# All 24 head groups in one stream, with each batch's other work in beats inside the other batch's groups

### Which function is being tuned?

```python
x = x + attn_a(layernorm(x))      # A: window of 128 keys; gate between it and a latent attention
x = x + ffn(layernorm(x))         # F0
x = x + attn_b(layernorm(x))      # B: 16 heads of 64 channels, 64x64 scores over 1024 tokens
x = x + ffn(layernorm(x))         # F1

def ffn(x):                       # S = 1024 here, B = 2
    x = x + attn(rmsnorm(x, n1_w), qkv_w, o_w)
    x = x + moe(rmsnorm(x, n2_w), gate_w, up_w, down_w)
    return x
def attn(x, qkv_w, o_w):          # 16 heads of 8, causal softmax
    a = einsum('bhqd,bhkd->bhqk', q, k) * hd ** -0.5
    a = softmax(where(mask, -1e9, a), axis=-1)
    return einsum('bhqk,bhkd->bhqd', a, v)... @ o_w.T
def moe(x, gate_w, up_w, down_w): # 8 gates, the top 2; 512 hidden units
    gp = softmax(xf @ gate_w.T); ew, _ = top_k(gp, 2)
    ew = ew / (sum(ew) + 1e-9)
    return (silu(xf @ up_w.T) @ down_w.T) * sum(ew)
```

### What does the change do?

The three cores become one list of 24 groups, walked by every engine in the same order (`Table`). The work between the cores is cut into beats, one short piece each on the engines concerned, and the beats of one batch are laid into the groups of the other batch; those of the last batch of F1 come after the last group. A beat takes a PSUM pair of 1024 columns from the same ring of two as the row maxima (of four in the tail). The stores of queries and keys, and the loads, are split by halves of the sequence. ScalarE's square roots of the norms become an integer guess and three Newton steps on VectorE; its Silu becomes an exp on ScalarE with an addition, a reciprocal and a product on VectorE; the hidden units lie in pv_t instead of probs. The set-up before the first core stays.

```diff
+AFTER_A = HEADS + [("own", 0), ("add", 0), ("sum", 0), ("diff", 0), ("gate", 0), ("mix", 0), ("turn_o", 0), ("pause", 0),
+                   ("out", 0)]
+QKV = [("stats", 0), ("stats", 1), ("root", 0), ("root", 1), ("norm", 0), ("norm", 1), ("turn", 0), ("pause", 0),
+       ("qk", 0), ("split", 0), ("v", 0), ("split", 1), ("store", 0), ("qk", 1), ("split", 2), ("split", 3), ("store", 1)]
+AFTER_F = HEADS + [("turn_o", 0), ("pause", 0), ("proj", 0), ("zstats", 0), ("zstats", 1), ("zroot", 0), ("znorm", 0),
+                   ("znorm", 1), ("turn_2", 0), ("pause", 0), ("gates", 0), ("up", 0), ("top", 0), ("up", 1), ("silu", 0),
+                   ("up", 2), ("silu", 1), ("weights", 0), ("up", 3), ("silu", 2), ("weights", 1), ("silu", 3)
+                   ] + [("down", i) for i in range(2 * TPC)]
...
+        windows = [(HALF + 0.12, GROUPS - 1.25, side("a", 0, AFTER_A) + side("q0", 0, QKV)),
+                   (GROUPS + 0.12, GROUPS + HALF - 1.1, side("a", 1, AFTER_A) + side("q0", 1, QKV)),
+                   (GROUPS + HALF + 0.12, 2 * GROUPS - 1.1,
+                    side("f0", 0, AFTER_F) + side("b", 0, CHANNEL) + side("q1", 0, QKV)),
+                   (2 * GROUPS + 0.12, 2 * GROUPS + HALF - 1.1,
+                    side("f0", 1, AFTER_F) + side("b", 1, CHANNEL) + side("q1", 1, QKV)),
+                   (2 * GROUPS + HALF + 0.12, 3 * GROUPS - 0.3, side("f1", 0, AFTER_F))]
+        table = Table([PLAN_A] * GROUPS + [PLAN_F] * 2 * GROUPS, windows, side("f1", 1, AFTER_F))
...
+            for g in range(ALL):
+                for k in range(table.plans[g].ns):
+                    to = table.next(g, k)
+                    for m in range(table.rounds(g, k)):
+                        for entry in table.entries(g, k, m):
+                            if entry[0] == "max":
+                                pe_max(pe, entry[1], entry[2])
+                            elif entry[0] == "side":
+                                pe_side(pe, *entry[1:])
+                        if m == ST_RING:
+                            pe_values(pe, g, k)
+                        if m < table.tiles_next(g, k):
+                            pe_score(pe, to[0], to[1], m)
...
-                    nc.scalar.activation(PR[:, c % 2 * G + f, :], bank, ACT.Silu).then_inc(s_aempty, 1)
+                nc.scalar.activation(hidden(b, i), bank[:, :], ACT.Exp, scale=-1.0).then_inc(s_upe, 1)
+                nc.scalar.copy(XU[:, i % 2, :], bank[:, :]).then_inc(s_sact, 1)
...
+                    h = hidden(b, i)
+                    link(v.tensor_scalar(h, h, 1.0, None, ALU.add))
+                    link(v.reciprocal(h, h))
+                    v.tensor_tensor(h, h, XU[:, i % 2, :], ALU.mult).then_inc(s_silu, 1)
...
+            def inverse_root(dst, of):
+
+                y, t, vv = root_y[:, :], root_t[:, :], root_v[:, :]
+                link(v.tensor_copy(vv, of))
+                link(v.tensor_scalar(t.bitcast(I32), vv.bitcast(I32), 1, None, ALU.logical_shift_right))
+                link(v.tensor_scalar(y.bitcast(I32), t.bitcast(I32), -1.0, float(0x5F3759DF), ALU.mult, ALU.add))
+                for n in range(3):
+                    link(v.scalar_tensor_tensor(out=t, in0=y, scalar=-0.5, in1=y, op0=ALU.mult, op1=ALU.mult))
+                    link(v.tensor_tensor(t, t, vv, ALU.mult))
+                    last = v.scalar_tensor_tensor(out=dst if n == 2 else y, in0=t, scalar=1.5, in1=y, op0=ALU.add, op1=ALU.mult)
+                    if n < 2:
+                        link(last)
+                return last
```

More of the change, by code:

```diff
@@ L112, in core_plan @@
     plan.cleared = [k for k, s in enumerate(steps) if s[6] is not None]
-    LAG = 0.11
     plan.alone = plan.second + (1 if local else 4)
     plan.chunk = sum(s[0] == 0 for s in steps)
[L117 to L144, removed]
+    plan.cols = [s[3] for s in steps]
+    plan.weight = [m[3] * len(m[1]) for m in maxes]
     plan.k_half = max(k for k, s in enumerate(steps) if s[0] == 0 or s[1] < TPB // 2)
@@ new lines, with __init__, entries, rounds @@
+class Table:
+    def __init__(self, plans, windows, tail):
+        self.plans = plans
+        self.groups = len(plans)
+        self.tile0 = [sum(p.nt for p in plans[:g]) for g in range(self.groups + 1)]
+        self.step0 = [sum(p.ns for p in plans[:g]) for g in range(self.groups + 1)]
+        points = [(g, k, m, g + (sum(p.cols[:k]) + p.cols[k] * m / len(p.tiles[k])) / sum(p.cols))
+                  for g, p in enumerate(plans) for k in range(p.ns) for m in range(len(p.tiles[k]))]
+        c_a = sum(plans[0].cols[:plans[0].chunk - 1]) / sum(plans[0].cols)
+        items = []
+        for g, p in enumerate(plans):
+            first = p.alone if g == 0 else 0
+            t0 = 0.0 if g == 0 else c_a if g == 1 else g - 1 + LAG
+            t1 = c_a - 1e-6 if g == 0 else g + LAG
+            done, total = 0, sum(p.weight[first:])
+            for e in range(first, p.nm):
+                items.append((t0 + (t1 - t0) * done / total, ("max", g, e)))
+                done += p.weight[e]
+        for t0, t1, beats in windows:
+            for n, beat in enumerate(beats):
+                together = beat[4] % TPC if beat[3] == "down" else 0
+                items.append((t0 + (t1 - t0) * (n - together + 0.5) / len(beats) + 1e-9 * together, beat))
+        for g in range(self.groups):
+            p = plans[g]
+            if g > 1:
+                items.append((g - 2 + sum(p.cols[:p.k_half + 1]) / sum(p.cols) + 0.05, ("load", g, 0)))
+                items.append((g - 1 + 0.01, ("load", g, 1)))
+        items.sort(key=lambda i: i[0])
+        self.at, self.pre, self.tail = {}, [("max", 0, e) for e in range(plans[0].alone)], tail
+        here = 0
+        for t, entry in items:
+            if entry[0] == "side" and entry[3] == "down" and entry[4] % TPC:
+                here += 1
+            while here + 1 < len(points) and points[here + 1][3] <= t:
+                here += 1
+            self.at.setdefault(points[here][:3], []).append(entry)
+        order = self.pre + [e for p in points for e in self.at.get(p[:3], [])]
+        self.slot, self.owner, self.fills, self.frees = {}, [], {}, {}
+        count = {"act": 0, "dve": 0}
+        for entry in order + tail:
+            side = entry[0] == "side"
+            if entry[0] == "load" or side and (entry[3] not in SLOT_USERS or entry[3] == "down" and entry[4] % TPC):
+                continue
+            self.slot[entry] = len(self.owner)
+            self.owner.append(entry)
+            if side:
+                self.fills[entry] = len(self.fills) + 1
+                count[SLOT_USERS[entry[3]]] += 1
+                self.frees[entry] = count[SLOT_USERS[entry[3]]]
+        self.first_tail = min([self.slot[e] for e in tail if e in self.slot])
+        self.bank, self.prev, last = [], [], {}
+        for n in range(len(self.owner)):
+            bank = n % 2 if n < self.first_tail else (n - self.first_tail) % 4
+            self.bank.append(bank)
+            self.prev.append(last.get(bank))
+            last[bank] = n
+    def entries(self, g, k, m):
+        return self.at.get((g, k, m), [])
+    def rounds(self, g, k):
+        return max(len(self.plans[g].tiles[k]), self.tiles_next(g, k))
+    def tiles_next(self, g, k):
+        to = self.next(g, k)
+        return len(self.plans[to[0]].tiles[to[1]]) if to else 0
+    def next(self, g, k):
+        if k + 1 < self.plans[g].ns:
+            return g, k + 1
+        return (g + 1, 0) if g + 1 < self.groups else None
@@ L151, in span, with side @@
+def side(stage, b, beats):
+    return [("side", stage, b) + beat for beat in beats]
 def span(at, n):
@@ new lines, in program, with core, layer_start, tile_count @@
+        table = Table([PLAN_A] * GROUPS + [PLAN_F] * 2 * GROUPS, windows, side("f1", 1, AFTER_F))
+        def core(g):
+            return (sa, sf[0], sf[1])[g // GROUPS]
+        def layer_start(g):
+            return g // GROUPS * GROUPS
+        def tile_count(n):
+            g = max(g for g in range(ALL) if table.tile0[g] <= n)
+            return g, n - table.tile0[layer_start(g)] + 1
+        def wait_exp(eng, n):
+            g, count = tile_count(n)
+            eng.wait_ge(core(g).exp, count)
@@ new lines, in wait_scores, with wait_pv, wait_evac, wait_rows @@
+        def wait_scores(eng, n):
+            g, count = tile_count(n)
+            eng.wait_ge(core(g).sfull, count)
+        def wait_pv(eng, n):
+            g = max(g for g in range(ALL) if table.step0[g] <= n)
+            eng.wait_ge(core(g).pvstep, n - table.step0[layer_start(g)] + 1)
+        def wait_evac(eng, n):
+            eng.wait_ge(core(n // 2).evac, n - 2 * layer_start(n // 2) + 1)
+        def wait_rows(eng, g, half):
+            eng.wait_ge(core(g).rows[half], (g % GROUPS + 1) * QUADS * 16)
@@ new lines, in wait_max_read, with key, wait_side_read, claim @@
+        def wait_max_read(eng, g, e):
```

(163 more changed lines are left out.)

1084 lines of the change are left out of this document (526 added, 558 removed).

### Where does the old version spend its time?

The page is one execution under the profiler, slowest core; times in us unless marked ns, Lnnn a source line. Parts: engine busy times, 40 slices in busy tenths (PEclk is TensorE's granted clock), DMA queues, the critical chain, the costliest instruction groups (busy, mean ns, idle before and its releaser), DMA issues.

```text
span 1031.0 us, 16676 instructions
## 1 busy us (share of the span) xinstructions
PE 870.2 (84%) x6413; PEld 460.4 (45%) x6413; DVE 697.6 (68%) x1272; ACT 520.8 (51%) x1017; POOL 239.2 (23%) x332
## 2 busy tenths in 40 slices
PE   1797888887357799999999899486789999999988
PEld 0486455554233333434444467363233444333456
DVE  7973565654886687877776446838768777777353
ACT  1431355554032367677776654122257776676742
POOL 9500354555331011111111100022001111111120
PEclk9967799999676799999999999777689999999999
DMA  6330322210014221111110000005031111110001
GB/s 174 108 66 1 111 67 71 71 48 1 0 54 121 67 62 43 29 48 32 41 47 1 1 1 1 1 1 156 18 106 36 36 48 47 48 47 2 2 0 42
DMA packets 54591, 47.91 MB, mean 46 GB/s; under 512 B 13640, under 2 KB 48112, under 8 KB 54384
## 3 DMA queue, kind: packets, MB, share of 16 engines
q1 hardware_dynamic: 52640, 46.30, 17.0%
q10 hardware_dynamic: 1872, 0.55, 0.3%
HBM read 32.80 MB, written 13.63 MB: 45 GB/s over the span
## 4 chain that ended last, share of the span: by engine, by line
PE 61%; DVE 21%; ACT 6%; POOL 4%; issue 4%; DMA 2%; SPq 1%; ACTq 0%; DVEq 0%
PE pv_bank L452 14%; PE score_bank L434 13%; PE max_bank L407 13%; DVE neg_max L1040 7%; ACT probs L761 5%; PE max_bank L411 4%; PE max_bank L632 3%; PE score_bank L640 2%; PE max_bank L488 2%; POOL probs L1420 2%; DVE stats L966 1%; POOL probs L1416 1%; SPq L1333 1%; DVE qk_split L1017 1%; DVE normed L990 1%
## 5 line engine op out<-in xcount | busy, mean ns | idle before, releaser
L1040 DVE TENSOR_REDUCE neg_max<-max_bank 128x4 f32<-128x1024 f32 (+7 forms) x416 | 422.0, 1044 | 171.3 <-PE max_bank L411 170.0
L761 ACT ACTIVATE probs<-score_bank 128x512 f32<-128x512 f32 (+2 forms) x784 | 391.3, 555 | 258.0 <-PE score_bank L434 250.0
L407 PE MATMUL max_bank<-k_rows,q_rows 96*128 96x256 bf16 (+3 forms) x1024 | 267.5, 329 | 14.5 <-DVE neg_max L1040 6.3
L434 PE MATMUL score_bank<-q_rows,k_rows 98*128 98x512 bf16 (+3 forms) x1056 | 248.8, 316 | 27.3 <-DMA q_rows<-neg_max_rows 20.5
L452 PE MATMUL pv_bank<-probs,v_all 128*9 128x512 f32 (+3 forms) x2112 | 202.4, 456 | 22.6 <-POOL probs L1420 18.6
L1406 POOL TENSOR_SCALAR_AFFINE_SELECT probs<-probs 128x512 f32<-128x512 f32 x128 | 81.6, 637 | 459.7 <-ACT probs L761 459.5
L434 PEld LDWEIGHTS score_bank<-q_rows,k_rows 98*128 98x128 bf16 x1056 | 89.0, 99 | 186.7 <-ACT probs L761 105.4
L407 PEld LDWEIGHTS max_bank<-k_rows,q_rows 96*128 96x128 bf16 x1024 | 96.9, 101 | 98.9 <-DVE neg_max L1040 38.4
L411 PE MATMUL max_bank<-causal_n,ident_b 128*128 128x128 bf16 x512 | 110.7, 230 | 0.0
L411 PEld LDWEIGHTS max_bank<-causal_n,ident_b 128*128 128x128 bf16 x512 | 52.5, 103 | 39.0 <-issue 6.8
L452 PEld LDWEIGHTS pv_bank<-probs,v_all 128*9 128x9 f32 x2112 | 32.2, 88 | 83.3 <-issue 21.9
(11 more groups left out here) (256 smaller groups left out, 823.9 us busy)
## 6 DMA issues: line engine op xcount, KB each, us to landing
q_rows<-qk_parts SPq DMA_DIRECT2D x144, 96.0 KB
k_rows<-qk_parts SPq DMA_DIRECT2D x144, 96.0 KB
qk_parts<-qk_split SPq DMA_DIRECT2D x48, 256.0 KB, 3.6
q_rows<-neg_max_rows SPq DMA_DIRECT2D x192, 2.0 KB
b_qkv_w<-L_attn_b_w_qkv SPq DMA_DIRECT2D x1, 1536.0 KB, 10.2
x<-L_attn_a_x SPq DMA_DIRECT2D x2, 512.0 KB, 5.8
out<-x SPq DMA_DIRECT2D x4, 256.0 KB, 2.3
b_out_w<-L_attn_b_w_out SPq DMA_DIRECT2D x1, 512.0 KB, 11.3
```

The source lines that it names most:

```text
L407: mm = nc.tensor.matmul(bank[:, at + k:at + k + w], QA[par][0:MROW, qb // HQ, j, qb % HQ * P:(qb % HQ + 1) * P], KA[par][0:MROW, j, k0 + k ...
L434: mm = nc.tensor.matmul(bank[:, at:at + nq], KA[par][:, j, kb * P:(kb + 1) * P], QA[par][:, c, j, q0 - c * CH:q0 - c * CH + nq], start=u = ...
L761: nc.scalar.activation(PR[:, half + heads[0]:half + heads[0] + nh, 0:nq], st[n % ST_RING][:, 0:nh * nq].rearrange("p (h q) -> p h q", h=nh ...
L1040: v.tensor_reduce(nmax[:, heads[0]:heads[0] + nh, qb], src[:, :, 0:nk], AX.X, ALU.max, negate=True).then_inc(s.mfree, 1)
```

### How fast was the old version?

| what | us |
|---|---|
| median of the runs | 1027.96 |
| the profiled execution | 1032.68 |
| its span in the profile | 1031.0 |
| TensorE busy | 870.2 (84%) |
| VectorE busy | 697.6 (68%) |
| ScalarE busy | 520.8 (51%) |
| GpSimd busy | 239.2 (23%) |
| VectorE, row maxima (416 instructions) | 422.0 |
| ScalarE, exp of the scores (784) | 391.3 |
| stretch 0 to 107 us, start: TensorE / VectorE busy | 72.72 / 76.31 |
| stretch 107 to 248 us, core of A: TensorE / VectorE busy | 121.20 / 81.85 |
| stretch 750 to 978 us, core of F1: TensorE / VectorE busy | 221.84 / 164.05 |

### What was expected?

VectorE was taken to decide, TensorE alone ending near 900 us. The sum was 1031 - 327 (dissolved stretches) + 268 (VectorE work) + 15 (tail) + 55 (imbalance and waits) = 1042 us; predicted 1040 us, range 985 to 1105.

### What happened to the run time?

The kernel now needs 17.2% more time.

The change made the kernel slower: 1207.99 us (four runs, 1203.08 to 1211.32) against 1029.2 us for the kernel before beside it. The ratio is 1.172, 95% interval 1.165 to 1.180. The profiled execution has a span of 1209.6 us against 1031.0.

The account below looks back on a forecast made before the run.

Parts of the forecast that it names:

- That TensorE sets the pace in the cores: In the attention cores before the change, TensorE was taken as the limit: busy 218.69 of 228.00 us, VectorE 164.33.
- The new work of VectorE: On VectorE, sixteen hand-made silu pieces were to add 140 us and sixteen Newton roots 32 us.
- that some 115 us of VectorE's idle time in the cores could be used: Of VectorE's idle 59 + 64 + 64 us in the cores, some 115 us were to absorb work from beats.
- The 268: VectorE's work moved into the cores or new, 383 us in all, left 268 us after using idle time.
- The block of 8.8 us against two banks: In the stream, one silu piece on VectorE was to stop TensorE about 6 us, with only two max banks.
- the 55 us of waits: Term in the sum for silu blocks, alternating TensorE-heavy and VectorE-heavy beats and waits within a beat, put at 50 to 60 us.
- The imbalance, 50 to 60 us: In the stream, beats heavy on TensorE alternating with beats heavy on VectorE, plus blocks and waits, were to cost 50 to 60 us.
- The clock: TensorE's granted clock, quoted as 0.99 in the cores and 0.70 and 0.82 between them; the sum had no term for it.
- The tail: The last batch's work after the cores was to run alone as a chain of about 65 us, VectorE filling 50.
- the term of 15 us: In the last batch's tail, the part of the 65 us chain not filled by VectorE, added as 15 us.
- The way to the other side: Beats pack well, TensorE keeps clock 1.0, imbalance costs only 15 us: about 1000 us; faster by over 1% had chance 0.33.

### Why was the prediction wrong?

**The measured cause.** The silu made by hand on VectorE is the main cause. Sixteen pieces of 128x1024 take 136 us there (the reciprocal 6553 ns each), and with Silu back on ScalarE as one table function the kernel took 1091 us instead of 1208: by the ratios to the kernel before, 113 us of the 177. With the reciprocals alone left out it took 1103 us. The Newton steps of the roots are the second: with them left out as well it took 1058 us, another 32 us for 23 us of instructions. The last 32 us remain with VectorE's old amount of work (701 against 698 us busy), the beats still in the stream. What part of them is the stream's, what the 28 table loads of 1283 ns for Silu, and what the stores and loads of queries and keys by halves (their queue has 7% of this kernel's chain, against 1% before) stays open.

**That TensorE sets the pace in the cores: right, but only outside the beats.** With half of the row maxima's work left out as well as the silu, the kernel was 51 us faster than with the silu alone on ScalarE; the first four groups, which hold no beats, gained 1 us of that.

**The new work of VectorE: right.** I priced the silu at 140 us and the roots at 32. The silu took 136 and the roots 35, and VectorE's total rose by 160 us, some work of the kernel before having gone.

**The step that failed: that some 115 us of VectorE's idle time in the cores could be used, with TensorE's part of the beats at no price.** The forecast was 1031 - 327 + 268 + 15 + 55 us: the span before, less the stretches between and behind the cores, plus what VectorE had to do in the stream, the rest of the tail, and waits. The 268 were 383 us of VectorE's work (211 from those stretches, 172 new) less those 115. It left VectorE 172 us of idle time in all (1042 us less 698 + 172 us of work). VectorE was idle for 333 us before and 352 us after, and the span grew by 179 us for 160 us of added work: on balance none of it was used. Most of the experiments say the same of each piece: 105 us of reciprocals were worth 99 us and 23 us of Newton steps 32 us. The exception is the maxima: with Silu on ScalarE, a long stretch with 36 us less of them (147 to 111 us of VectorE's work) became 13 us shorter, 225 to 213 us.

The sum also took out the 327 us between and behind the cores whole and put back VectorE's work alone, so that TensorE's 236 us there (61 + 129 + 45, rounded) stood at nothing. That work was not free. A long stretch took 251 us against 116.5 for four groups without beats, and 75 us of the difference are busy time of TensorE (190.5 against 115.2 us). With 22 us of its down projection left out, Silu being on ScalarE, the kernel was 21 us faster.

I had averaged the two engines over whole stretches. The stream is in order on both engines, a tile of the maxima passes from one to the other through two banks, and a beat stands at one place. In the silu section VectorE is full (43.9 of 47 us, TensorE 27.5), and what it lacks there is not made up for by its idle time in groups further on. But that is not all: in seven windows of a long stretch the larger of the two engines' work adds up to 207 of 251 us, so for some 44 us each waits for the other or for a transfer. In the two long stretches each engine was idle for about a quarter of the time, in the first 60 and 70 of 251 us.

**The block of 8.8 us against two banks: wrong as a mechanism.** I put part of the 55 us of waits on one such silu piece, which was to stop TensorE for 6 us because only two banks lie between the engines. With the silu on VectorE cut into quarters, with places for row maxima in between, the kernel took 1212 us; TensorE's longest wait for the maxima halved, 7.5 to 3.6 us, and their sum went from 86 to 94. The cuts added 20 us of work, in which a small gain can hide. The amount of work matters far more than its grain.

**The imbalance, 50 to 60 us: far too small.** The beats and the tail cost 491 us beyond the groups' plain time, against the 309 us that the same count gives for the kernel before. Without the silu and the Newton steps on VectorE it is still 336 us (1051.3 - 177.5 - 72 - 466). With half of the maxima's work left out and no silu, a long stretch still took 213 us, 96 over plain groups. By the trace 61 us of these are more busy time of TensorE (176 against 115 us) and 35 more idle time. Which hand-overs make up that idle time was not tried.

**The clock: left out of the sum.** The same 6413 matmuls kept TensorE busy for 912.5 us against 870.2, and the granted clock is 0.87 over the span against 0.909. It was 0.75 in the silu section and 0.73 in the 38 us behind it, so TensorE's beats ran slower just where it had waited. With the silu on ScalarE the long stretches had 0.89 instead of 0.85, and TensorE was busy for 33 us less, 879.5 us, with the same matmuls. So a part of the 113 us came by the clock; how much was not separated. The work between the cores had run at 0.70 and 0.82; the long stretches, in which most of it now lay, had 0.85 and 0.86 where the cores of F had had 0.99.

**The tail: 65 us forecast, 78 measured,** of which the silu is 31 (47 us with it on ScalarE). VectorE was busy for 50 of them, as forecast, so the term of 15 us was 28. The four pieces run one behind the other on VectorE from 1164 to 1200 us, and TensorE waits for them for 25 us.

**The way to the other side,** that the beats pack well and cost 15 us of imbalance, was the one furthest from what happened. Slower by over 1% had the largest of the three chances, but on a forecast 12 us above the kernel before; it was 179 us, beyond the upper end of the range.

### What carries over to other kernels?

An engine with 20 to 30% of idle time next to the one that sets the pace is not a store to be drawn on by the average: where work is laid into an in-order stream, look at the place it lands and take the larger of the two engines' works there, group by group. Here even that gave too little, 207 of 251 us. What is taken out with a stretch has to be put back for both engines. Before moving a table function to VectorE, price its reciprocal by the column, and ask whether ScalarE had room for it; a change of where work stands and a change of which engine does it should be timed separately. Cutting a long instruction into pieces brought nothing here, where the work around it already filled the engine.

### What did the runs show of the hardware?

A reciprocal on VectorE costs 6.4 ns a column at 128x1024 (6553 ns), 5.3 times the product of the same size (1225 ns), and 6.8 ns a column in pieces of 256 (1753 ns). The Trainium skill, in "VectorE: DVE Perf Modes", section "First, the fixed hardware budget", says that the reciprocal runs as an iterative divide with a repeat count. The trace does not show such steps; the time of 5.3 products would fit them.

A change of ScalarE's table between exp and Silu cost 1283 ns a load, and the function began right behind it, as here in the kernel with Silu on ScalarE (timeline: start, us, instruction):

```profile
485.65 0.59 ACT L893 ACTIVATE probs<-score_pv_banks 128x512 f32<-128x512 f32 x1
...
486.26 1.28 ACT L939 ACT_TABLE_LOAD   x1
...
487.56 1.02 ACT L939 ACTIVATE pv_t<-max_bank 128x1024 f32<-128x1024 f32 x1
```

From the end of the exp to the start of the Silu there are 1.32 us. The Trainium skill, in "ScalarE: Activation LUTs", section "What ACT_TABLE_LOAD costs", gives the same 1283 ns for the load and another 1380 ns or so for a drain, 2.66 us in all; this trace shows the load's time and no such drain, and the measurement decides.

The stores and loads of queries and keys show in a place of their own: between 649 and 672 us the chain of the changed kernel runs almost wholly over the issue of stores, one after another at about 0.6 us each, their landing, and the loads and rows behind them, while TensorE is busy for 17.1 of the 25 us from 650 to 675. The chain gives the queue that issues them 6% of the span, against 1% before. No run changed this, so what it costs is not shown.
